# A two-layer graph network: the last 28 of 98 destination blocks take their source rows from a table in SBUF

## The chip, the cores and the metric

The kernel runs on one core of one Trainium2 chip. The metric is the device time of one execution in microseconds (us), the median of several. Engines in the profile: PE is TensorE (PEld its weight loads), DVE is VectorE, ACT is ScalarE, POOL is GpSimd, SP is SyncE (SPq its DMA queue).

## The reference

12500 nodes of 128 features, 212500 directed edges (200000 drawn at random and one self loop for each node), sorted by destination. All in f32.

```python
edge_index = jnp.stack([src, dst])
h = jnp.maximum(_layernorm(x, axis=-1), 0.0)
x = x + relu(h @ w_s + segment_sum((h @ w_n)[src], dst))          # layer 0
h = jnp.maximum(_layernorm(x, axis=-1), 0.0)
# layer 1, on h:
att = sigmoid(h[src] @ W_att[:d] + h[dst] @ W_att[d:] + b_att)
aggregated = segment_sum((h[src] @ W_msg + b_msg) * att, dst)
gi = aggregated @ W_ih.T + b_ih;  gh = h @ W_hh.T + b_hh
r = sigmoid(i_r + h_r);  z = sigmoid(i_z + h_z);  n = tanh(i_n + r * h_n)
h_new = (1 - z) * n + z * h
x = x + gamma * (h_new - mean) * rsqrt(var + BN_EPS) + beta        # mean, var over the nodes
```

The segment sum is moved ahead of w_n: the kernel sums rows of h and multiplies the sum.

## The kernel before

**Blocks, steps and tiles.** The nodes lie in 98 destination blocks of 128. The sorted edges are cut into steps of 17 tiles of 128 edges, one step for each block. Since the edges are sorted and each node has 17 of them on average, tile j of a step can only touch a window of 128 destinations that begins 8 columns further with each j. `agg` holds the sums, features on partitions, nodes in columns.

**One tile.** POOL gathers the source rows of its 128 edges from DRAM by an indirect DMA, one row to a partition (L528 in `gather_tiles`, called by `gathers` and `packed_gathers`). DVE builds `select`, a 128x128 table of zeros and ones, by comparing each edge's destination with the window's columns. PE multiplies rows by select into PSUM (`sums`, L1428), which adds the tile into the step's sums, and DVE adds these to agg (`add_sums`, L956). Rows and select have two buffers, one for each parity of the step.

**Stages.** Layer 0 has three. (1) 18 steps gather rows of the input x and normalise each gathered row, 306 gathers; meanwhile all nodes are normalised once into `h0_table`. (2) 8 steps gather from h0_table, 136 gathers; select is built at L1038. (3) 72 packed steps, 1149 gathers: self loops are taken out of the edge list, so that a step has 16 tiles. The packing is done on the chip for each step: one-hots of the target slot on DVE (`pack_places`, L1202), 34 or so products on PE (L1525), indices and destinations out of PSUM on DVE (`pack_out`, L1210 to L1222). The select of a whole step is one instruction of DVE, 2048 columns wide (`select_packed`, L1243). The self loop's term is added by DVE (`self_sums`). Layer 1 is 98 packed steps, 1564 gathers from `msg_table`, whose rows are the message (128) and the attention's source term. ACT makes the gate (L770), DVE weighs select by it (L1331), 128 columns at a time.

**Work for each node block.** Layer 0: transpose, two products with w_s and w_n (`conv`), residual and statistics (`residual0`), normalising (`norm0`), transpose (`turn_norm`), product with W_msg (`project`, `message0`), and three writes by SP: x1, the transposed h, and the row of msg_table. Layer 1: 8 products of the GRU, sigmoid and tanh on ACT, some vector work. At the end come the batch normalisation, the residual and the output.

**Order.** It is written out by hand. Loops run over pairs of steps; semaphores tie the engines. POOL runs through gathers in order and is held only by an index that isn't ready or a buffer of rows that isn't free.

## Times and profile before

| what | value |
|---|---|
| median of 3 runs | 4232.95 us (4231.87 to 4233.71) |
| span of the profiled execution | 4219.0 us |
| PE busy | 2452.2 us (58%) |
| DVE busy | 2558.4 us (61%) |
| ACT busy | 1040.6 us (25%) |
| POOL busy | 3173.3 us (75%) |
| gathers (indirect DMA of 128 rows) | 3155 |

The span runs from the first to the last record of one profiled execution. The windows by stage split it at 14.54 us (first gather), 626 us (packed steps of layer 0), 2168 us (layer 1) and 4170 us (last gather done). A gather's busy time on POOL is the time in which POOL writes the descriptors of the DMA; the data land about 2.5 us after the issue.

### The profile page before, as it was taken

How to read it: one execution, taken by the hardware profiler on the slowest of the kernel's cores; microseconds unless marked ns; L12 is line 12 of the kernel's file. 1: busy time of each engine (PE TensorE's matmuls, PEld its weight loads, DVE VectorE, ACT ScalarE, POOL GpSimd, SP SyncE). 2: the span in 40 equal slices, each digit the busy share in tenths (PEclk: the TensorE clock that was granted, in tenths of full speed). 3: DMA queues.
4: the chain of work that ended last, by engine and by line, in shares of the span. 5: the costliest groups of instructions: out<-in, count | busy, mean ns of one | idle time of the engine just before them, and what ended most of it. 6: DMA issues, size and time to landing. Idle time of an engine off the chain costs nothing.

```text
span 4219.0 us, 62880 instructions
## 1 busy us (share of the span) xinstructions
PE 2452.2 (58%) x17528; PEld 2127.1 (50%) x17528; DVE 2558.4 (61%) x10227; ACT 1040.6 (25%) x3065; POOL 3173.3 (75%) x3166
## 2 busy tenths in 40 slices
PE   3445446666666666666655555555565566666665
PEld 2344345555555555555545545544554555555554
DVE  5555545555555555555546666666666666666665
ACT  3555100000000000000013333333333333333333
POOL 6777777777777777777767777777777777777774
PEclk8555555555555555555556666666656655555556
DMA  5222222222222222222222222222222222222223
GB/s 132 77 79 74 57 57 59 59 59 59 59 59 59 60 58 59 59 59 59 59 55 65 64 64 64 64 64 65 64 64 64 64 64 64 65 64 64 64 64 99
DMA packets 212909, 275.57 MB, mean 65 GB/s; under 512 B 60677, under 2 KB 162094, under 8 KB 212577
## 3 DMA queue, kind: packets, MB, share of 16 engines
q0 software_dynamic: 100960, 219.78, 21.1%
q1 hardware_dynamic: 111908, 55.32, 4.6%
q8 instruction: 16, 0.26, 0.0%
q14 instruction: 25, 0.20, 0.0%
HBM read 241.97 MB, written 32.89 MB: 65 GB/s over the span
## 4 chain that ended last, share of the span: by engine, by line
POOL 62%; issue 22%; DMA 4%; PE 4%; DVE 4%; ACT 1%; SPq 1%; POOLq 0%; DVEq 0%; ACTq 0%
POOL rows L528 62%; PE ps L1428 4%; DMA rows<-msg_table,idxC 3%; DVE select L1331 1%; ACT gate L770 1%; SPq L426 1%; DVE dstC L1219 1%; DMA out<-rows 0%; ACT rows L629 0%; DMA rows<-in_x,idx 0%; DVE packed_s L1210 0%; DVE idxC L1222 0%; DVE packed_w L1214 0%; DVE moveT L1084 0%; DVE agg L956 0%
## 5 line engine op out<-in xcount | busy, mean ns | idle before, releaser
L1428 PE MATMUL ps<-select,rows 128*128 128x128 f32 x6318 | 1642.9, 420 | 1415.3 <-DVE select L1331 693.8
L1428 PEld LDWEIGHTS ps<-select,rows 128*128 128x128 f32 x6318 | 1329.9, 301 | 1609.0 <-DVE select L1331 731.1
L528 POOL DMA_INDIRECT rows<-msg_table,idxC x1564 | 1525.8, 976 | 494.3 <-issue 477.5
L528 POOL DMA_INDIRECT rows<-h_table,idxC x1149 | 1174.0, 1022 | 350.1 <-issue 349.8
L1202 DVE TENSOR_SCALAR h0s<-offsets,move_c 128x384 bf16<-128x384 bf16 (+2 forms) x3228 | 800.2, 318 | 246.8 <-PE ps L1525 131.8
L770 ACT ACTIVATE gate<-adx,rows 128x128 f32 (+1 forms) x1568 | 543.4, 393 | 1364.0 <-DMA rows<-msg_table,idxC 1364.0
L1331 DVE SCALAR_TENSOR_TENSOR select<-win,dstC,gate 128x128 f32<-128x128 f32 x1568 | 448.2, 347 | 581.8 <-ACT gate L770 574.1
L528 POOL DMA_INDIRECT rows<-in_x,idx x306 | 321.3, 1050 | 110.1 <-issue 91.1
L1525 PEld LDWEIGHTS ps<-values,h0s 128*128 128x128 bf16 x8499 | 314.4, 105 | 126.9 <-DVE h0s L1202 96.4
L1525 PE MATMUL ps<-values,h0s 128*128 128x4 bf16 x8499 | 310.3, 167 | 78.3 <-DVE h0s L1202 76.6
L956 DVE TENSOR_TENSOR agg<-agg,ps 128x248 f32 (+3 forms) x196 | 81.0, 413 | 436.9 <-PE ps L1428 434.0
L618 ACT ACTIVATE row_std<-row_mv,eps 128x1 f32<-128x1 f32 (+2 forms) x152 | 45.1, 296 | 903.0 <-DVE row_mv L977 903.0
L1589 PE MATMUL ps<-agg,w_gates 128*128 (+1 forms) x392 | 138.3, 456 | 89.9 <-DVE agg L956 89.9
L528 POOL DMA_INDIRECT rows<-h_table,idx x136 | 148.5, 1092 | 41.4 <-issue 41.1
L1243 DVE TENSOR_TENSOR select<-dstC,win 128x2048 f32<-128x2048 f32 x72 | 164.0, 2278 | 3.6 <-issue 3.6
L1589 PEld LDWEIGHTS ps<-agg,w_gates 128*128 128x128 f32 x392 | 101.7, 319 | 117.8 <-issue 115.6
L1448 PE MATMUL ps<-weight_s,h0T 128*128 128x128 f32 x196 | 75.0, 485 | 90.7 <-ACT aggs L657 60.2
L629 ACT ACTIVATE rows<-rows,row_shift,row_rstd 128x128 f32<-128x128 f32 x306 | 124.7, 479 | 0.1
L1590 PE MATMUL ps<-h1T,w_gates 128*128 128x128 f32 x392 | 123.4, 418 | 0.0
L672 ACT ACTIVATE adx<-ps,b_all 128x128 f32 (+1 forms) x98 | 36.0, 367 | 313.4 <-PE ps L1464 311.8
L668 ACT ACTIVATE h1T<-ps 128x128 f32<-128x128 f32 x98 | 27.2, 278 | 343.0 <-PE ps L1456 343.0
L973 DVE BATCH_NORM_STATS2 row_stats<-rows 128x6 f32<-128x128 f32 x306 | 69.7, 280 | 67.9 <-DMA rows<-in_x,idx 67.9
(194 smaller groups left out, 2614.1 us busy)
## 6 DMA issues: line engine op xcount, KB each, us to landing
rows<-msg_table,idxC POOLq DMA_INDIRECT x1564, 2.5
rows<-h_table,idxC POOLq DMA_INDIRECT x1149, 2.5
msg_table<-msgb SPq DMA_DIRECT2D x98, 72.0 KB, 1.6
x_rows<-x1b SPq DMA_DIRECT2D x98, 64.0 KB
h1t_blocks<-h1T SPq DMA_DIRECT2D x98, 64.0 KB
h_table<-h0s SPq DMA_DIRECT2D x14, 448.0 KB, 3.0
...
```

What stands on the lines that cost most here:

```text
L528: pool.indirect_dma_start(out=rows[:, par, j, 0:width], out_offset=None, in_=table, in_offset=bass.IndirectOffsetOnAxis(ap=of[:, par, j:j ...
L629: last = nc.scalar.activation(rows[:, par, j, 0:D], rows[:, par, j, 0:D], ACT.Relu, bias=row_shift[:, j + 1:j + 2], scale=row_rstd[:, j + ...
L770: last = nc.scalar.activation(gate[:, j], adx[:, bass.ds(i * P + STRIDE * j, P)], ACT.Sigmoid, bias=rows[:, par, j, D:D + 1])
L956: v.tensor_tensor(to, to, ps_agg[:, par, 0:width], ALU.add).then_inc(sums_added[layer], 1)
L1202: last = v.tensor_scalar(hot[:, s - PACKS[g][0], 0:w], offsets[:, k * P:k * P + w], move_c[:, s:s + 1], None, ALU.is_equal)
L1243: last = v.tensor_tensor(select[:, par, 0:TPC], dstC[:, par, 0:TPC].unsqueeze(2).to_broadcast([P, TPC, P]), win[:, 0:TPC], ALU.is_equal)
L1331: last = v.scalar_tensor_tensor(out=select[:, par, j], in0=win[:, j], scalar=dstC[:, par, j:j + 1], in1=gate[:, j], op0=ALU.is_equal, op1= ...
L1428: return t.matmul(ps_agg[:, par, at:at + P], lhsT=rows[:, par, j, 0:D], rhs=select[:, par, j], start=(j == 0), stop=(j == end - 1), skip_g ...
L1448: t.matmul(ps_c[:, 0:D], lhsT=h0T[:, par], rhs=weight_s[:], start=True, stop=False)
L1525: last = t.matmul(ps_p[:, 4 * to:4 * to + 4], lhsT=hot[:, s - PACKS[g][0], n * P:(n + 1) * P], rhs=values[:, s, :], start=(g == 0 and s == ...
L1589: t.matmul(ps_g1[par][:, g * P:(g + 1) * P], lhsT=w_gates[:, g], rhs=block, start=True, stop=False)
L1590: t.matmul(ps_g1[par][:, g * P:(g + 1) * P], lhsT=w_gates[:, 3 + g], rhs=h1T[:, par], start=False, stop=True)
```

## The change

**Split by blocks.** Blocks 0 to 69 (NP=70) keep the gathers from DRAM, but in their unpacked form in both layers: 70 steps of 17 tiles and one step of 8, 1198 gathers a layer, from h0_table (rows of 128) and msg_table (rows of 132). Packing and self terms are gone. A step is cut into four groups of 4, 4, 4 and 5 tiles; the program is unrolled over these groups, called passes (282 of them have gathers, the layer has up to 292).

**Blocks 70 to 97.** They form NG=14 groups of 256 destinations. `table` holds all 98 blocks of normalised h in SBUF (layer 0), and in layer 1 the rows of msg_table, loaded back by `load_table`. The edges of a group are fetched by two indirect DMAs of 128 rows of 37 edges (L568) and sorted on the chip into NBK=52 buckets of at most 128 slots: a bucket stands for two of the 98 source blocks; the pair that is the group itself has its self loops too and is split over four buckets, by destination. A chunk is 4 buckets in layer 0 (182 chunks) and 3 in layer 1 (252). For each chunk DVE makes one-hots of the source row (`make_o`, two instructions, one for each source block) and of the destination (`make_sel`, or in layer 1 `weigh_chunk` behind ACT's `gate_chunk`). PE multiplies table by one-hot (`gather`, two products for each bucket), ACT copies the result from PSUM (`keep_x`), PE multiplies it by the 256 destinations' one-hots into `ps_acc` (`scatter`), and DVE adds each group to agg (`add_group`). Chunks are spread evenly over passes 12 to 272 (layer 0) and 2 to 268 (layer 1).

**The sort.** One group every 8 passes, over the first 112 passes of layer 0, each step of it in its own pass: `sort_hot`, `sort_scan`, `sort_places`, `sort_rank`, two `sort_half`, `sort_dcol` on DVE, `sort_prefix`, `sort_rows` and `sort_turn` on PE, `keep_sort` on ACT. SP writes the row of source offsets to DRAM (`slo_tab`) and reads it back, broadcast to all partitions, for each chunk (`load_slo`). At pass 116 all engines wait for a flag that says whether every bucket held its edges; if not, the blocks go through the general loop that was there before.

**The start.** All of x is loaded to `table` and normalised there by DVE and ACT (`chunk_stats`, `chunk_shift`, `chunk_norm`) before any gather; SP writes it to h0_table. POOL clears agg.

The core of the diff:

```diff
-            def gathers(i, par, table):
-                pool.wait_ge(idx_ready, i + 1).then_inc(own_waits, 1)
-                gather_tiles(par, idx, TPB, table, D)
-            def packed_gathers(i, par, before, table, width, tiles=TPC):
-                pool.wait_ge(pack_ready, i + (before + 1)).then_inc(own_waits, 1)
-                gather_tiles(par, idxC, tiles, table, width)
+            def gather(layer, v):
+                s, g, j0, j1 = group_tiles(v)
+                if s >= 2:
+                    pool.wait_ge(sums_part[layer][g], s - 1)
+                for j in range(j0, j1):
...
+                            out=rows[:, s % 2, j, 0:D], out_offset=None, in_=h0_table,
...
+            pool.wait_ge(h0_out, 16 * 7)
...
+            def keep_x(layer, n):
+                act.wait_ge(x_done[layer], n + 1)
+                if n > LAG[layer]:
+                    act.wait_ge(scattered[layer], n - LAG[layer])
+                b = len(chunk_buckets(layer, n))
+                nc.scalar.copy(x_of(layer, n)[:, 0:b, :], psx_of(layer, n)[:, 0:b, :]).then_inc(x_kept[layer], 1)
...
-                last = v.tensor_tensor(select[:, par, 0:TPC], dstC[:, par, 0:TPC].unsqueeze(2).to_broadcast(
-                    [P, TPC, P]), win[:, 0:TPC], ALU.is_equal)
+            def select_group(v):
+                s, g, j0, j1 = group_tiles(v)
...
+                v_.tensor_tensor(select[:, j0:j1], of.unsqueeze(2).to_broadcast([P, j1 - j0, P]),
+                                 iota_c[:].unsqueeze(1).to_broadcast([P, j1 - j0, P]), ALU.is_equal
+                                 ).then_inc(sel_ready[0][g], 1)
+            def make_o(layer, n):
...
+                for h in range(2):
+                    last = v_.tensor_tensor(obuf[:, n % 2, h, 0:w], slo_all[:, n % 4, 0:w],
+                                            pcol[:, h:h + 1].to_broadcast([P, w]), ALU.is_equal)
+                last.then_inc(o_ready[layer], 1)
+            def make_sel(n):
...
+                v_.tensor_tensor(sel_of(0, n)[:, 0:len(b)],
+                                 dcol[:, n // CPG[0], b[0]:b[-1] + 1].unsqueeze(2).to_broadcast([P, len(b), GW]),
+                                 iota_d[:].unsqueeze(1).to_broadcast([P, len(b), GW]), ALU.is_equal
+                                 ).then_inc(sel_done[0], 1)
+            def sort_hot(g):
+                own(v_.tensor_tensor(hotb, code_all[:, g].unsqueeze(1).to_broadcast([P, NBK, TW]),
+                                     iota_b[:].unsqueeze(2).to_broadcast([P, NBK, TW]), ALU.is_equal))
+            def sort_scan(g):
...
+                own(v_.tensor_tensor_scan(place.rearrange("p b t -> p (b t)"),
...
+            def sort_places(g):
...
+                own(v_.tensor_tensor(place, place, sort_ends[:, 0:NBK].unsqueeze(2).to_broadcast([P, NBK, TW]),
+                                     ALU.add))
...
+                own(v_.tensor_tensor(place, place, hotb, ALU.mult))
...
+            def sort_rank(g):
+                settle()
+                own(v_.tensor_reduce(rank[:], place.rearrange("p b t -> p t b"), AX.X, ALU.add))
+            def sort_half(g, h):
...
+                own(v_.tensor_tensor(hot_r[:, 0:n], rank[:, t0:t1].unsqueeze(2).to_broadcast([P, n, P]),
+                                     iota_r[:].unsqueeze(1).to_broadcast([P, n, P]), ALU.is_equal))
+                for q, of in enumerate((slo1_all, d1_all)):
+                    last = v_.tensor_tensor(edge_v[:, 0:n, 64 * q:64 * q + NBK],
+                                            hotb[:, :, t0:t1].rearrange("p b t -> p t b"),
+                                            of[:, g, t0:t1].unsqueeze(2).to_broadcast([P, n, NBK]), ALU.mult)
...
+            def gather(layer, n):
...
+                for i, b in enumerate(chunk_buckets(layer, n)):
+                    for h, k in enumerate(bucket_blocks(g, b)):
...
+                        last = t.matmul(to[:, i, :], lhsT=o_hot(n, h, i), rhs=table[:, k, 0:f],
+                                        start=(h == 0), stop=(h == 1))
...
+            def scatter(layer, n):
...
+                for i, b in enumerate(of):
+                    last = t.matmul(ps_acc, lhsT=x_of(layer, n)[:, i, 0:D], rhs=sel_of(layer, n)[:, i],
+                                    start=(b == 0), stop=(b == NBK - 1))
```

In the changed kernel select_group is L1079, weigh_group L1088, add_sums L1099, make_o L1107, make_sel L1116, weigh_chunk L1125, add_group L1132, the sort L1135 to L1183; on PE sums is L1401, gather L1420, scatter L1435. L872 and L1084 of the kernel before turn the edge lists out of PSUM into `dstT` and `moveT`.

**POOL, layer 0, before:** the packed steps' gathers, in a loop over pairs of steps (idxC: packed indices of the source rows).

```order
L528 DMA rows<-h_table,idxC 128x128 x33
L577 UNCONDITIONAL_BRANCH
L577 ISA
L528 DMA rows<-h_table,idxC 128x128 x16
L540 REGISTER_ALU
L528 DMA rows<-h_table,idxC 128x128 x16
L577 REGISTER_ALU
L577 COMPARE_AND_BRANCH
L528 DMA rows<-h_table,idxC 128x128 x28
```

The same place after: behind the clearing of agg and the general loop's body, which is skipped, all gathers of layer 0 stand in a row.

```order
L568 DMA obuf<-dst_tab,rr_i 128x37
L574 MEMSET agg 128x12672
L604 TENSOR_LOAD bad_i
L604 ISA x2
L577 COMPARE_AND_BRANCH
L578 UNCONDITIONAL_BRANCH
L578 ISA
L580 DMA gen_row<-h_table,gen_src 128x128
L578 REGISTER_ALU
L578 COMPARE_AND_BRANCH
L577 UNCONDITIONAL_BRANCH
L592 DMA rows<-h_table,srcT 128x128 x493
```

The gathers are no longer in loops, and 493 stand ahead of the flag's wait at pass 116 (705 behind it).

**DVE, layer 0, before:** the packing of one step (h0s: one-hots), then its select.

```order
L1202 TENSOR_SCALAR h0s<-offsets,move_c 128x256
L1202 TENSOR_SCALAR h0s<-offsets,move_c 128x384 x5
L1025 RECIPROCAL nst<-nst 128x1
L1027 TENSOR_SCALAR hnb<-x1b,nst 128x128
L1202 TENSOR_SCALAR h0s<-offsets,move_c 128x384 x2
L1202 TENSOR_SCALAR h0s<-offsets,move_c 128x256
L1202 TENSOR_SCALAR h0s<-offsets,move_c 128x384 x7
L1202 TENSOR_SCALAR h0s<-offsets,move_c 128x256
L1202 TENSOR_SCALAR h0s<-offsets,move_c 128x128
L1243 TENSOR_TENSOR select<-dstC,win 128x2048
L1034 TENSOR_TENSOR msgb<-ps,b_msg_all 128x129
L956 TENSOR_TENSOR agg<-agg,ps 128x248
```

After, two passes of the sort phase (late: memory of the sort's bins, its one-hots and its products; slo_all: source offsets; dcol: destinations of the slots).

```order
L1107 TENSOR_TENSOR obuf<-slo_all,pcol 128x512 x2
L1116 TENSOR_TENSOR selbuf<-dcol,iota_d 128x1024
L1079 TENSOR_TENSOR select<-dstW,iota_c 128x512
L1099 TENSOR_TENSOR agg<-agg,ps 128x256
L1165 TENSOR_REDUCE rank<-late 128x37
L1132 TENSOR_TENSOR agg<-agg,ps 128x256
L1107 TENSOR_TENSOR obuf<-slo_all,pcol 128x512 x2
L1116 TENSOR_TENSOR selbuf<-dcol,iota_d 128x1024
L1079 TENSOR_TENSOR select<-dstW,iota_c 128x640
L1173 TENSOR_TENSOR late<-rank,iota_r 128x2432
L1176 TENSOR_TENSOR late<-late,slo_all 128x19x52
L1176 TENSOR_TENSOR late<-late,d_all 128x19x52
```

A step's one-hots of 384 columns and its one wide select have become, in each pass, a select of 512 or 640 columns, three one-hots of a chunk, and a part of the sort.

**PE, layer 0, before:** sums and packing products beside the node work.

```order
L1428 MATMUL ps<-select,rows 128x128 x2
L1525 MATMUL ps<-values,h0s 128x4 x18
L1428 MATMUL ps<-select,rows 128x128
L1456 MATMUL ps<-ident,hnb 128x128
L1428 MATMUL ps<-select,rows 128x128 x2
L1525 MATMUL ps<-values,h0s 128x4 x17
L1428 MATMUL ps<-select,rows 128x128
L1463 MATMUL ps<-weight_m,h1T 128x129
L1464 MATMUL ps<-h1T,att_d_all 128x128
L1428 MATMUL ps<-select,rows 128x128 x2
```

After, three passes of the sort phase (obuf and selbuf: the chunk's one-hots; xbuf: the rows taken from the table).

```order
L1401 MATMUL ps<-select,rows 128x128 x5
L1485 MATMUL ps<-weight_m,h1T 128x130
L1464 MATMUL ps<-ident,table 128x128
L1401 MATMUL ps<-select,rows 128x128 x4
L1420 MATMUL ps<-table,obuf 128x128 x8
L1435 MATMUL ps<-selbuf,xbuf 128x256 x4
L1401 MATMUL ps<-select,rows 128x128 x4
L1450 MATMUL ps<-late 116x128 x19
L1420 MATMUL ps<-table,obuf 128x128 x8
L1435 MATMUL ps<-selbuf,xbuf 128x256 x4
```

The small products of the packing have given way to twelve of a chunk (eight from the table, four of 256 columns) and the sort's 19 or 18 of 128 columns.

## Rows read from the trace of the kernel before

**Rows 1.** The page: span, and the chain that ended last by engine
```profile
span 4219.0 us, 62880 instructions
...
POOL 62%; issue 22%; DMA 4%; PE 4%; DVE 4%; ACT 1%; SPq 1%; POOLq 0%; DVEq 0%; ACTq 0%
```

**Rows 2.** Windows: stretch, us, busy of PE, PEld, DVE, ACT, POOL, PEclk, DMA, GB/s
```profile
14.54:436.00 421.46, 188.94 (x777) 161.09 (x777) 242.50 (x1189) 215.13 (x579) 322.00 (x307) 0.63 0.32 85
...
626.00:2150.00 1524.00, 972.04 (x6597) 803.40 (x6598) 855.00 (x3298) 135.67 (x432) 1173.96 (x1149) 0.51 0.22 59
...
2168.00:4170.00 2002.00, 1164.14 (x9459) 1054.94 (x9460) 1324.76 (x5392) 642.51 (x1945) 1525.77 (x1564) 0.62 0.26 64
4170.00:4219.00 49.00, 21.60 (x145) 19.15 (x144) 26.95 (x48) 20.78 (x31) 0.00 (x0) 0.74 0.48 138
```

**Rows 3.** Timeline of POOL, gathers: start us, us, what [idle before <-releaser]
```profile
14.54 1.44 POOL L528 DMA_INDIRECT rows<-in_x,idx  x1 [10.73 <-DVE idx L839]
...
2148.93 0.94 POOL L528 DMA_INDIRECT rows<-h_table,idxC  x1 [0.30 <-issue]
2167.94 0.95 POOL L528 DMA_INDIRECT rows<-msg_table,idxC  x1 [18.07 <-issue]
...
4151.20 0.94 POOL L528 DMA_INDIRECT rows<-msg_table,idxC  x1 [0.30 <-issue]
...
4169.03 0.94 POOL L528 DMA_INDIRECT rows<-msg_table,idxC  x1 [0.30 <-issue]
```

**Rows 4.** Lines by form: name, shapes xcount | busy us, mean ns | idle before
```profile
L1331 DVE SCALAR_TENSOR_TENSOR select<-win,dstC,gate 128x128 f32<-128x128 f32 x1568 | 448.2, 347 | 581.8 <-ACT gate L770 574.1
...
L1243 DVE TENSOR_TENSOR select<-dstC,win 128x2048 f32<-128x2048 f32 x72 | 164.0, 2278 | 3.6 <-issue 3.6
...
L1300 DVE TENSOR_TENSOR tmp<-tmp,rz 128x128 f32<-128x128 f32 x98 | 28.6, 292 | 3.4
...
L994 DVE BATCH_NORM_STATS2 chunk_stats<-adx 128x6 f32 x98 | 20.2, 277 | 0.0
...
L1377 DVE TENSOR_TENSOR rows<-ps,adx 128x896 f32<-128x896 f32 x14 | 15.0, 1089 | 9.4 <-DMA out<-rows 6.0 <-PE ps L1622 3.4
...
L1084 DVE TENSOR_TENSOR moveT<-ps,dstT 128x392 bf16<-128x392 f32 x4 | 7.3, 1820 | 3.7 <-PE ps L1505 3.7
...
L872 DVE TENSOR_SCALAR dstT<-ps,flags 128x392 f32<-128x392 f32 x4 | 3.3, 895 | 1.2 <-PE ps L1390 1.2
```

**Rows 5.** Timeline: gathers beside a reduction and beside a wide instruction
```profile
19.82 0.94 POOL L528 DMA_INDIRECT rows<-in_x,idx  x1 [0.30 <-issue]
19.82 2.41 DVE L854 TENSOR_REDUCE flags<-agg 98x1 f32<-98x2176 f32 x1
...
709.27 2.28 DVE L1243 TENSOR_TENSOR select<-dstC,win 128x2048 f32<-128x2048 f32 x1
...
710.31 2.06 POOL L528 DMA_INDIRECT rows<-h_table,idxC  x1 [0.30 <-issue]
...
3200.72 1.14 DVE L1331 SCALAR_TENSOR_TENSOR select<-win,dstC,gate 128x128 f32<-128x128 f32 x4
```

**Rows 6.** Timeline of PE: the same eight passes over four tiles, twice
```profile
3205.79 1.16 PE L1428 MATMUL ps<-select,rows 128*128 128x128 f32 x8 [1.76 <-DVE select L1331]
...
3211.07 2.07 PE L1428 MATMUL ps<-select,rows 128*128 128x128 f32 x8 [2.77 <-DVE select L1331]
```

**Rows 7.** Windows: PE busy (first) and granted clock in shorter stretches
```profile
60.00:65.00 5.00, 5.00 (x26) 4.88 (x25) 0.36 (x3) 4.06 (x12) 0.36 (x1) 1.00 0.69 180
...
1000.00:1500.00 500.00, 319.78 (x2184) 263.95 (x2182) 279.23 (x1072) 43.97 (x140) 385.13 (x378) 0.51 0.22 59
...
3264.00:3268.00 4.00, 2.35 (x34) 2.15 (x32) 2.84 (x13) 1.33 (x5) 3.09 (x4) 1.00 0.21 51
4195.00:4205.00 10.00, 8.26 (x68) 6.99 (x65) 7.93 (x8) 9.51 (x10) 0.00 (x0) 1.00 0.94 278
```

**Rows 8.** Timeline of the SP queue at the start: the loads of x
```profile
3.63 26.01 SPq L426 DMA_DIRECT2D adx<-in_x  x14
```

2260 lines of the change are left out of this document (1125 added, 1135 removed).

## The prediction

> **What bounds the kernel now.** I read the chain of work that ended last first, then the windows by stage, then POOL's timeline. The chain is 62% POOL's gathers and 22% issue [rows 1], the issue being mostly the 0.30 us that POOL spends between two of them. The stages say the same: 1149 gathers in the 1524 us of layer 0's packed part (1.33 us each) and 1564 in the 2002 us of layer 1 (1.28 us each) [rows 2]. A gather that nothing disturbs takes 0.94 us behind 0.30 us of issue, so the next starts 1.25 us later [rows 3]. PE is busy for 972 of 1524 us, DVE for 855 [rows 2]; both wait for gathered rows. So time is the number of gathers by their pitch, plus three ends: 14.5 us ahead of the first gather, 18.07 us between the layers, and 49 us behind the last [rows 2, 3].
>
> **What lengthens a gather.** A gather beside a wide reduction keeps its 0.94 us. One that starts 1.04 us into the 2.28 us vector instruction of L1243 takes 2.06 us: it ends 0.82 us after that instruction does [rows 5]. The difference that matters is that L1243 reads two SBUF tensors. I price this hold, for a DVE instruction of L us with two SBUF inputs: (L-0.12)^2/2.5 us where L is below 1.25, and L-0.74 where it is longer (a start anywhere in the 1.25 us pitch; the 0.12 is 0.94 less 0.82). For L1243 it gives 1.54, and the row shows 1.12, so the price is, if anything, high. The page "SBUF — State Buffer" of the Trainium skill (section "Who interferes with whom") says that a vector instruction with two SBUF inputs and a GpSimd instruction that reads SBUF exclude one another for a whole instruction. By that rule, which these rows agree with, the change's new vector work lengthens the gathers that are left.
>
> **Gathers removed.** 70 blocks of 17 tiles and one step of 8 are 1198 gathers a layer, 2396 in place of 3155. At 1.25 us that is 1498 us a layer.
>
> **Vector durations.** Two inputs from SBUF, f32: 292 ns at 128 columns and 2278 at 2048 [rows 4], so 1.034 ns a column: 512 columns 0.69, 640 0.82, 1024 1.22, 1924 2.15, 2432 2.67, 2304 2.54 us. Scalar-tensor-tensor back to back: four in 1.14 us [rows 5], 0.285 at 128 columns and, by the same slope, 0.42 at 256; the 384 columns of layer 1's one-hots 0.56.
>
> **Layer 0, DVE.** Each pass u builds one select: 212 of 0.69 and 70 of 0.82 (204 us). Each of 182 chunks takes two one-hots of 0.69 and one of 1.22 (473 us). The 98 nodes keep about 2.1 us each (206), the window sums 30. Each of 14 sorts: four instructions over 1924 columns (8.6 with the scan taken as one of them), two comparisons (5.2), a reduction and four products that read the sorted bins across their rows, and some 3.5 of small ones and waits. Reading or writing across rows is in the trace: 392 columns take 895 ns at L872, where 896 dense columns from PSUM take 1089, so about two cycles a column; L1084, which reads, writes and narrows across rows, takes 1820, about four [rows 4]. I take two cycles, since the products write dense rows: the reduction 4.2, the products 2.2, 2.2, 2.1 and 2.1. A sort is then 30 us, and with four cycles and a scan of two cycles a column 44. DVE's sum in layer 0 is 1330 us, which fits under POOL on average. It isn't even: the 14 sorts lie in the first 112 of 288 passes. There eight passes cost DVE 5.8 + 0.8 + 4.2 + 14.6 + 30 = 55 us, and it also waits at residual0 for PE's conv of the same pass, which stands behind that pass's chunk; I put 5 to 10 us on that.
>
> **Layer 0, POOL.** Holds: 212 selects at 0.13 and 70 at 0.20 (42 us), 182 chunks at 2 x 0.13 + 0.48 (135), and 14 sorts at 15 (four at 1.41, 1.93, 1.80, four products at 1.4): 210. So 1498 + 387 = 1885 us. In the sort phase that is 62.8 us for eight passes, against DVE's 60 to 65; two engines that need the same time and wait for one another lose some more. I add 60 there, 5 us in each of 12 rounds, and 30 for the rest of the layer. Layer 0: 1975 us. Its bounds are 1498 (holds cost nothing) and 2155 (the 44 us sort: 14 x 14 more on DVE less what POOL's slack takes).
>
> **Layer 1, DVE and POOL.** 1198 weighings at 0.285 hold a gather for 0.01 each, 504 one-hots of 0.56 for 0.076, 728 weighings of 0.42 for 0.035, small ones 9: 85 us. DVE itself has 341 + 280 + 306 + 245 for nodes + 30 = 1200 us, POOL 1498 + 85 = 1583. I add 80 for waits along gate, weighing and matmul, where PE is not always at full clock. Layer 1: 1663.
>
> **PE.** Eight passes over four tiles take 1.16 us at one clock and 2.07 at the other [rows 6]; with the load of the last tile taken off, 0.24 and 0.445 us for a product of 128 columns. I take a 256-column product as two. Layer 0 has 1198 + 182 x 16 + 98 x 5 = 4600 of them: 1113 us at 2.4 GHz, 2047 at 1.2. Layer 1 has 1198 + 2912 + 588 = 4700: 1128 or 2090. So PE fits beneath POOL at 2.4 GHz and not at 1.2. PE busy throughout has the full clock at 60 us; 83% busy has it too at the end; 59% has it around 3264; 64% busy over 500 us in the packed steps has 0.51, that is 1.2 GHz [rows 7]. In the new kernel PE would have 60 to 72% work at full clock, but at half clock it has a backlog and is busy without a gap, the state that raised the clock in the rows. I take it as mostly 2.4 GHz.
>
> **The ends.** No gather can start before every block is normalised and h0_table written. The loads of x are issued until 29.6 us [rows 8]. I let DVE count edges till 40, ten more than the last of those loads; 98 statistics at 0.277 [rows 4] are 27, seven rounds of small and scaling operations 4 us each, the last write 7: first gather at 102 (70 to 140). The boundary's 18 us become 25, since the last block's chain also writes ad_row; the tail stays near 50. Where 28 indirect DMAs of edge rows and the clearing of agg lie on POOL, the normalising covers them.
>
> **Sum.** 102 + 1975 + 25 + 1663 + 50 = 3815 us of span. The median 4232.95 is 14 us above the profiled span of 4219.0, so **3830 us**, 9.5% less.
>
> **Rivals.** *The floor:* the holds and the sort cost almost nothing, as the 1.12 for 1.54 of L1243 hints at a little; 102 + 1498 + 25 + 1498 + 50 + 14 is 3190, with a tenth of the holds and of the waits 3260. *A heavier sort:* four cycles a column and a slow scan, 3830 + 180 = 4010. *PE bound (slower):* PE's work at 1.2 GHz takes the place of the gathers as the limit. This ends on the other side: 102 + 2047 + 25 + 2090 + 50 + 14 = 4328, and with waits in it some 4450. It decides from a mean pass of 7.17 us (4219 less 177 of ends, over 564 passes), where POOL needs 5.3 to 7.9 and PE at 1.2 GHz 7.3. For it speak the packed steps at 0.51; against it that those steps had gaps that PE at half clock would not have here. The page "TensorE: Matmul & The Clock Gate" (section "Loop structure matters more than you think") of the Trainium skill says that matmuls in bursts with waits for data between them run at the lower clock. By that rule, with PE waiting for gathers, this rival would come out. *The change doesn't do what it says:* were an edge group larger than 4736 or a bucket than 128, the last 28 blocks would go through the general loop, many milliseconds. Counted on the reference's inputs, the largest group is 4457 edges and the largest bucket 119.
>
> **How the numbers follow.** Forecast 0.58; heavier sort 0.14; floor 0.10; PE bound 0.17; general loop 0.01. Faster by over 0.2% (about what a measurement of this kernel can tell from no change): 0.58 + 0.14 + 0.10, less 0.02 for cases between, 0.80; same 0.02; slower 0.18. The range leaves out the floor and the worse part of PE bound: 3450 to 4400.
>
> **What would show it.** First gather near 102. Gathers of 0.94 us that become 1.2 to 3 beside L1079, L1107, L1116 and the sort's lines, with a mean near 1.28 in layer 0 and 1.02 in layer 1. Eight passes of the sort phase in 65 to 70 us, later ones in 50. PE's clock above 0.8 in both layers. Wrong would be: gathers at 0.94 beside L1116; POOL waiting for PE's L1401 for much of a layer; a sort's products well over 2.2 us.

## The result, and the profile after

The changed kernel takes 3913.26 us (median of 4 runs, 3911.72 to 3922.53) against 4233.33 us; the ratio is 0.9247 with a 95% interval of 0.9234 to 0.926, 7.5% less. The forecast was 3830 us (9.5% less) with a range of 3450 to 4400: the direction and the range held, the time came out 83 us higher. That it isn't further off is in part luck, since two misses of opposite sign partly cancel, as the table by stage shows. The profiled execution has a span of 3920.0 us, so the sum of 3815 us missed the span by 105.

The windows of the changed kernel by stage, with the columns of [rows 2]: start, layer 0 up to pass 116, the wait for the flag there, the rest of layer 0, the boundary, layer 1, the tail.

```profile
0.00:108.60 108.60, 10.54 (x46) 7.93 (x46) 92.68 (x282) 30.36 (x78) 39.55 (x41) 1.00 0.61 161
108.60:1024.20 915.60, 526.59 (x3350) 490.47 (x3351) 666.16 (x781) 65.63 (x170) 692.95 (x493) 0.77 0.34 54
1024.20:1051.20 27.00, 22.91 (x166) 21.35 (x165) 16.14 (x39) 4.06 (x11) 0.04 (x1) 0.98 0.38 37
1051.20:2008.30 957.10, 723.33 (x4600) 661.23 (x4599) 489.56 (x1028) 116.11 (x318) 742.56 (x705) 0.88 0.66 83
2008.30:2038.70 30.40, 7.05 (x24) 5.03 (x23) 3.48 (x15) 1.41 (x5) 0.06 (x2) 0.50 0.13 19
2038.70:3867.40 1828.70, 1323.29 (x7897) 1218.55 (x7898) 1030.45 (x3081) 836.68 (x2459) 1373.83 (x1198) 0.84 0.33 74
3867.40:3920.00 52.60, 22.02 (x143) 20.17 (x142) 25.05 (x41) 20.67 (x30) 0.01 (x1) 0.69 0.60 170
```

Beside the forecast:

| stage | forecast, us | measured, us |
|---|---|---|
| to the first gather | 102 | 108.6 |
| layer 0 | 1975 | 1899.7 |
| boundary | 25 | 30.4 |
| layer 1 | 1663 | 1828.7 |
| tail | 50 | 52.6 |

Layer 1 is the miss, 166 us too long; layer 0 was forecast 75 us too long. The page's chain, which answers to [rows 1], no longer runs through POOL:

```profile
span 3920.0 us, 48070 instructions
...
PE 23%; DVE 11%; ACT 9%; issue 4%; POOL 1%; DMA 1%; POOLq 0%; DVEq 0%; SPq 0%; ACTq 0%
PE ps L1435 8%; PE ps L1420 5%; PE ps L1401 5%; ACT select L748 4%; DVE select L1088 4%; DVE selbuf L1125 3%; ACT selbuf L759 3%; DVE obuf L1107 3%; PE ps L1541 2%; PE ps L1542 2%; POOL rows L597 1%; DVE late L1282 1%; PE ps L1544 1%; PE ps
```

POOL was 62% of the chain and is 1%. Now the chain goes back and forth between PE, DVE and ACT. The lines of the page on the gathers of layer 0 and layer 1 and on the chunk's scatter, and the DVE lines by form (columns as in [rows 4]):

```profile
L592 POOL DMA_INDIRECT rows<-h_table,srcT x1198 | 1435.6, 1198 | 490.5 <-issue 407.8
L597 POOL DMA_INDIRECT rows<-msg_table,srcT x1198 | 1373.9, 1147 | 485.2 <-issue 372.6
L1435 PE MATMUL ps<-selbuf,xbuf 128*128 128x256 f32 x2912 | 845.5, 437 | 430.3 <-DVE selbuf L1125 411.9
```
```profile
L1107 DVE TENSOR_TENSOR obuf<-slo_all,pcol 128x512 f32<-128x512 bf16 x364 | 234.1, 684 | 13.3 <-PE ps L1420 13.1 <-issue 0.2
L1116 DVE TENSOR_TENSOR selbuf<-dcol,iota_d 128x1024 f32<-128x1024 f32 x182 | 222.3, 1222 | 2.9 <-PE ps L1435 2.9
L1079 DVE TENSOR_TENSOR select<-dstW,iota_c 128x512 f32<-128x512 f32 x207 | 140.3, 683 | 4.3 <-issue 4.3
L1140 DVE TENSOR_TENSOR_SCAN late<-ones,late 128x1924 bf16<-128x1924 f32 x14 | 58.3, 4166 | 0.5
L1165 DVE TENSOR_REDUCE rank<-late 128x37 f32<-128x1924 bf16 x14 | 53.8, 3845 | 0.0
L1173 DVE TENSOR_TENSOR late<-rank,iota_r 128x2432 bf16<-128x2432 f32 x14 | 37.6, 2683 | 0.0
L1155 DVE TENSOR_TENSOR late<-late,sort_ends 128x1924 bf16<-128x1924 bf16 x14 | 30.3, 2162 | 0.5
L1159 DVE TENSOR_TENSOR late<-late 128x1924 bf16<-128x1924 bf16 x14 | 16.2, 1156 | 0.6
L1176 DVE TENSOR_TENSOR late<-late,slo_all 128x988 bf16<-128x988 bf16 x14 | 28.6, 2043 | 0.0
```

A gather takes 1.198 us in the mean in layer 0 and 1.147 in layer 1, where 0.94 is undisturbed. Without 1198 x 0.94 = 1126 us the busy times leave holds of some 309 us in layer 0 and 248 in layer 1 (308 and 246 added up gather by gather). The idle time beyond 0.30 us a gather, which is waiting, is 100 us in layer 0 (27 of them for the flag) and 91 in layer 1; the boundary is left out. With 1198 x 1.244 = 1490 us these make 1898 and 1829 us: each layer is split into three parts, gathers undisturbed, holds, waits. The split says where POOL's time went, not what it would be worth to take a part away.

Where a hold is long in layer 1, three series of DVE instructions follow one another without a gap. The timeline (start us, us, then the instruction):

```profile
2893.85 1.39 DVE L1088 SCALAR_TENSOR_TENSOR select<-iota_c,dstW,select 128x128 f32<-128x128 f32 x5
2893.86 3.13 POOL L597 DMA_INDIRECT rows<-msg_table,srcT  x1 [0.30 <-issue]
2895.16 1.02 DVE L1107 TENSOR_TENSOR obuf<-slo_all,pcol 128x384 f32<-128x384 bf16 x2
2896.09 1.27 DVE L1125 SCALAR_TENSOR_TENSOR selbuf<-iota_d,dcol,selbuf 128x256 f32<-128x256 f32 x3
```

The gather that starts with L1088 at 2893.86 is over at 2896.99, 0.81 us after L1107's end at 2896.18. It wasn't let in between the five weighings, nor between them and L1107; it was let in between L1107 and L1125. And what PE and DVE wait for in the profile of waits (us in total, times, longest):

```profile
DVE late L1282 <- ACT late L730: 557.1, 95, 7.6
PE ps L1435 <- DVE selbuf L1125: 411.9, 124, 5.0
DVE select L1088 <- ACT select L748: 244.6, 88, 22.7
POOL rows L597 <- PE ps L1401: 112.6, 74, 5.6
```

DVE stands 557 us at mix1 (L1282), the first instruction of a pass with a node block, for ACT's sigmoids. Behind it are queued the weighing of the pass's tiles and chunk, and PE's scatter (L1435) waits 412 us for that weighing. POOL waits for PE in 74 places.

### The profile page after: what moved, and what is told of

The parts are those of the page before. It is cut to its first block and busy times, and to the rows that moved or that the text cites. A ratio compares the mean times of both kernels' runs of the same rounds, so it can differ in the third digit from the quotient of the medians.

```text
span 3920.0 us, 48070 instructions
## 1 busy us (share of the span) xinstructions
PE 2635.7 (67%) x16220; PEld 2424.7 (62%) x16220; DVE 2323.5 (59%) x5265; ACT 1074.9 (27%) x3071; POOL 2849.0 (73%) x2436
## 3 DMA queue, kind: packets, MB, share of 16 engines
q8 instruction: 132, 2.16, 0.2%
## 5 line engine op out<-in xcount | busy, mean ns | idle before, releaser
L592 POOL DMA_INDIRECT rows<-h_table,srcT x1198 | 1435.6, 1198 | 490.5 <-issue 407.8
L597 POOL DMA_INDIRECT rows<-msg_table,srcT x1198 | 1373.9, 1147 | 485.2 <-issue 372.6
L1435 PE MATMUL ps<-selbuf,xbuf 128*128 128x256 f32 x2912 | 845.5, 437 | 430.3 <-DVE selbuf L1125 411.9
L1435 PEld LDWEIGHTS ps<-selbuf,xbuf 128*128 128x128 f32 x2912 | 596.8, 218 | 529.9 <-issue 447.7
L1401 PE MATMUL ps<-select,rows 128*128 128x128 f32 x4792 | 742.5, 308 | 269.3 <-DMA rows<-h_table,srcT 209.0
L1401 PEld LDWEIGHTS ps<-select,rows 128*128 128x128 f32 x4792 | 707.3, 222 | 311.5 <-DMA rows<-h_table,srcT 227.9
L1420 PE MATMUL ps<-table,obuf 128*128 128x128 f32 (+1 forms) x5824 | 815.1, 297 | 4.3 <-DVE obuf L1107 4.3
L1420 PEld LDWEIGHTS ps<-table,obuf 128*128 128x128 f32 x5824 | 780.8, 214 | 6.1 <-DVE obuf L1107 5.7
L1107 DVE TENSOR_TENSOR obuf<-slo_all,pcol 128x384 f32<-128x384 bf16 (+2 forms) x868 | 482.9, 597 | 13.3 <-PE ps L1420 13.1
L1088 DVE SCALAR_TENSOR_TENSOR select<-iota_c,dstW,select 128x128 f32<-128x128 f32 x1173 | 331.6, 345 | 234.1 <-ACT select L748 234.0
L748 ACT ACTIVATE select<-late,rows 128x128 f32<-128x128 f32 x1198 | 375.6, 389 | 24.2 <-DMA rows<-msg_table,srcT 24.2
L1282 DVE SCALAR_TENSOR_TENSOR late<-ps,b_cols,late 128x128 f32<-128x128 f32 x98 | 34.3, 350 | 557.1 <-ACT late L730 557.1
L1125 DVE SCALAR_TENSOR_TENSOR selbuf<-iota_d,dcol,selbuf 128x256 f32<-128x256 f32 x728 | 308.5, 476 | 4.0 <-ACT selbuf L759 4.0
L1116 DVE TENSOR_TENSOR selbuf<-dcol,iota_d 128x1024 f32<-128x1024 f32 x182 | 222.3, 1222 | 2.9 <-PE ps L1435 2.9
L1079 DVE TENSOR_TENSOR select<-dstW,iota_c 128x512 f32<-128x512 f32 (+1 forms) x276 | 196.9, 717 | 4.3 <-issue 4.3
```

What stands on the lines that cost most here:

```text
L592: pool.indirect_dma_start(out=rows[:, s % 2, j, 0:D], out_offset=None, in_=h0_table, in_offset=bass.IndirectOffsetOnAxis(ap=srcT[:, s, j:j ...
L597: pool.indirect_dma_start(out=rows[:, s % 2, j, :], out_offset=None, in_=msg_table, in_offset=bass.IndirectOffsetOnAxis(ap=srcT[:, s, j:j ...
L748: last = nc.scalar.activation(select[:, j], adw_step[:, s % 2, STRIDE * j:STRIDE * j + P], ACT.Sigmoid, bias=rows[:, s % 2, j, D:D + 1])
L1088: last = v_.scalar_tensor_tensor(out=select[:, j], in0=iota_c[:], scalar=of, in1=select[:, j], op0=ALU.is_equal, op1=ALU.mult)
L1107: last = v_.tensor_tensor(obuf[:, n % 2, h, 0:w], slo_all[:, n % 4, 0:w], pcol[:, h:h + 1].to_broadcast([P, w]), ALU.is_equal)
L1116: v_.tensor_tensor(sel_of(0, n)[:, 0:len(b)], dcol[:, n // CPG[0], b[0]:b[-1] + 1].unsqueeze(2).to_broadcast([P, len(b), GW]), iota_d[:].u ...
```

## The experiments

All are the changed kernel with the edit shown. "Holds" and "waits" are POOL's busy time beyond 0.94 us and its idle time beyond 0.30 us for each gather, added up over the layer from POOL's timeline. A layer runs from its first gather to the end of its last. The kernel before took 4225 to 4233 us beside the different runs, so a few us between two kernels say nothing.

| kernel | median, us | layer 0 | layer 1 | holds, waits in layer 1 |
|---|---|---|---|---|
| the change | 3913.26 | 1900 | 1829 | 246, 91 |
| seam | 3909.28 | 1902 | 1824 | 68, 268 |
| o_scalar | 3872.07 | 1914 | 1768 | 92, 186 |
| all_scalar | 3814.07 | 1851 | 1765 | 82, 192 |
| light_sort | 3663.92 | 1648 | 1829 | 244, 94 |
| pe_twice2 | 4040.98 | 1949 | 1903 | 94, 318 |
| mix_late | 3858.64 | 1899 | 1772 | 162, 119 |
| order | 3818.65 | 1901 | 1725 | 232, 1 |
| order_o | 3784.2 | 1923 | 1677 | 103, 83 |
| order_pe | 3893.49 | 1954 | 1762 | 157, 115 |
| best1 | 3695.18 | 1804 | 1710 | 100, 119 |
| best2 | 3649.33 | 1789 | 1667 | 104, 72 |
| best2_ng15 | 3690.76 | 1782 | 1671 | 107, 115 |

**Are the holds the DVE instructions with two SBUF tensors?**

```diff
-                    last = v_.tensor_tensor(obuf[:, n % 2, h, 0:w], slo_all[:, n % 4, 0:w],
-                                            pcol[:, h:h + 1].to_broadcast([P, w]), ALU.is_equal)
+                    last = v_.tensor_scalar(obuf[:, n % 2, h, 0:w], slo_all[:, n % 4, 0:w],
+                                            pcol[:, h:h + 1], None, ALU.is_equal)
```

> The source one-hots (make_o, L1107) are made by a tensor-scalar instruction, one SBUF tensor and a column scalar, in place of one with two SBUF tensors. Theory H (a DVE instruction with two SBUF tensors keeps a gather waiting until it or the series it is in has ended): the gathers that were released at the end of L1107 lose their wait, so layer 1's time beyond 0.94 us a gather goes from 246 us to 90 to 130, layer 0's from 308 to 230 to 280, and the time is 3720 to 3790 us. Rival W (long gathers come from memory or the queue, and DVE only runs beside them): gathers stay as they are, 3890 to 3920 us. Rival P (PE and its waits set layer 1's pace): the gathers get shorter, POOL waits for L1401 instead, 3850 to 3913 us.

Measured: 3872.07 us (3871.3 to 3882.26), ratio to before 0.9162 (0.9147 to 0.9177). Layer 1's gathers, by the page of this kernel:

```profile
L597 POOL DMA_INDIRECT rows<-msg_table,srcT x1198 | 1219.3, 1018 | 576.9 <-issue 366.1
```

Holds fell from 246 to 92 us, within what theory H gave. The time did not: 41 us, since waiting for L1401 went from 112.6 to 210.8 us, as rival P said. Layer 0's holds rose a little (308 to 335), against H's 230 to 280: POOL met L1116 more often. Behind pass 116 holds rose from 80 to 102 us, and that stretch from 957 to 979 us.

The edit does a second thing, which matters for layer 1: it makes DVE's work there shorter. One source one-hot of 384 columns goes from 549 to 435 ns, some 54 us over 476 of them (first the changed kernel, then this one):

```profile
L1107 DVE TENSOR_TENSOR obuf<-slo_all,pcol 128x384 f32<-128x384 bf16 x476 | 242.0, 549 | 0.0
L1107 DVE TENSOR_SCALAR obuf<-slo_all,pcol 128x384 f32<-128x384 bf16 x476 | 186.9, 435 | 0.0
```

So the 60 us that layer 1 gained aren't shown to be the worth of the holds; the run named seam below takes more of them away without shortening DVE's work, and gains 5 us in layer 1.

The same for layer 0's select and destination one-hots, on top of o_scalar's edit:

```diff
-                v_.tensor_tensor(select[:, j0:j1], of.unsqueeze(2).to_broadcast([P, j1 - j0, P]),
-                                 iota_c[:].unsqueeze(1).to_broadcast([P, j1 - j0, P]), ALU.is_equal
-                                 ).then_inc(sel_ready[0][g], 1)
+                for j in range(j0, j1):
+                    last = v_.tensor_scalar(select[:, j], iota_c[:], of[:, j - j0:j - j0 + 1], None, ALU.is_equal)
+                last.then_inc(sel_ready[0][g], 1)
...
+                for i, q in enumerate(b):
+                    last = v_.tensor_scalar(sel_of(0, n)[:, i], iota_d[:], dcol[:, n // CPG[0], q:q + 1],
+                                            None, ALU.is_equal)
+                last.then_inc(sel_done[0], 1)
```

> Source one-hots (L1107), layer 0's select (L1079) and its destination one-hots (L1116) all by tensor-scalar instructions, one for each tile or bucket; layer 1's weighing still has two SBUF tensors. Theory H: layer 0's excess over 0.94 us a gather falls from 308 us to about 160 (the sort's part stays), layer 1's to 90 to 130; 3620 to 3720 us. Rival W: no change of the gathers, 3890 to 3920. Rival P: layer 0 gains less than half of its 150, 3750 or more.

Measured: 3814.07 us (3808.16 to 3817.08), ratio 0.902 (0.9005 to 0.9035), a miss by 94 us of the upper end of theory H and where rival P had it. Behind pass 116 the gathers are nearly undisturbed (26 us of holds in 705, for 80), and that stretch went from 957 to 904 us: 53 us of holds less, 53 us of time less, with DVE busy for 483 us in place of 490. POOL hardly waits there, and the holds pay in full. In the sort phase waits rose from 73 to 108 us while holds fell from 229 to 196, and nothing was gained.

**What does the sort cost?** Each wide instruction of the sort on 4 of 52 buckets or 2 of 19 columns. This kernel leaves out most of the sort, so the sums of the last 28 blocks are not the reference's, and its flag is always zero:

```diff
-                own(v_.tensor_tensor(hotb, code_all[:, g].unsqueeze(1).to_broadcast([P, NBK, TW]),
-                                     iota_b[:].unsqueeze(2).to_broadcast([P, NBK, TW]), ALU.is_equal))
+                own(v_.tensor_tensor(hotb[:, 0:4], code_all[:, g].unsqueeze(1).to_broadcast([P, 4, TW]),
+                                     iota_b[:, 0:4].unsqueeze(2).to_broadcast([P, 4, TW]), ALU.is_equal))
...
-                own(v_.tensor_reduce(rank[:], place.rearrange("p b t -> p t b"), AX.X, ALU.add))
+                own(v_.tensor_reduce(rank[:], place[:, 0:4].rearrange("p b t -> p t b"), AX.X, ALU.add))
```

> The sort's eight wide DVE instructions work on 4 of 52 buckets (or 2 of 19 columns) in place of all; order, waits, copies and PE's products stay, so the output isn't the reference's, and the flag for the general loop is forced to zero. My sum gave a sort 30 us of DVE and 15 us of holds and took the sort phase as bound by POOL with holds and by DVE together: the first 116 passes fall from 65 us for eight to 46 to 50, like the later ones, 220 to 260 us in all, 3655 to 3700 us. Rival: the phase is set by PE's and the node work's waits, and the sort fits in gaps: under 100 us, 3810 or more.

Measured: 3663.92 us, ratio 0.8663 (0.8646 to 0.868); 249 us, as expected. The windows of this kernel up to pass 116 and behind it:

```profile
108.30:788.70 680.40, 508.03 (x3513) 468.38 (x3513) 367.71 (x819) 69.70 (x181) 530.41 (x493) 0.88 0.47 74
789.90:1756.00 966.10, 723.28 (x4597) 660.97 (x4596) 489.42 (x1028) 116.13 (x318) 751.49 (x705) 0.88 0.62 82
```

680 us in place of 916, and the wait at the flag is gone as well (27 us to 1). DVE's busy time there fell by 298 us and the layer by 252. Of POOL's holds 163 us went, of its waits 73. So the sort is on the path in the sort phase, and it is the sort on DVE, not the flag, that costs the 27 us. The run takes the sort's time on DVE and its holds away together, and doesn't tell them apart.

**Has PE room?**

```diff
+                        if h == 0:
+                            t.matmul(to[:, i, :], lhsT=o_hot(n, h, i), rhs=table[:, k, 0:f], start=True, stop=True)
                         last = t.matmul(to[:, i, :], lhsT=o_hot(n, h, i), rhs=table[:, k, 0:f],
                                         start=(h == 0), stop=(h == 1))
```

> The first of the two products of each bucket on the table (L1420) is issued twice, as a group of its own that is then overwritten: 1456 products more over both layers at about 0.24 us, 350 us of PE at full clock; the output stays the reference's. Forecast's view (PE has room under POOL): the time grows by less than 120 us, 3913 to 4030. Rival P (PE bound): by 300 us or more, 4210 to 4280, or still more if the clock falls. The 92 us in layer 1 in which POOL waited for L1401 say that something of P holds there; then layer 1 takes most of the growth.

Measured: 4040.98 us, ratio 0.9557 (0.9538 to 0.9576): 128 us for 350 us of products, just above the bound of 120 and far from the 300 of a PE that is the limit. Layer 0 took 49, layer 1 74. Layer 1's POOL line shows how it grew:

```profile
L597 POOL DMA_INDIRECT rows<-msg_table,srcT x1198 | 1221.6, 1020 | 713.0 <-issue 364.2
```

The waits for PE tripled (112.6 to 348.9) and the holds went from 248 to 96: a POOL that waits more collides less. Holds and waits are not terms that add.

**What makes PE late in layer 1?** First, mix1 from the front to the end of DVE's pass:

```diff
             for u in range(UEND[1]):
-                if (m := at(1, u, 1)) is not None:
-                    mix1(m)
                 if 0 <= u - 1 < VEND:
                     weigh_group(u - 1)
...
+                if (m := at(1, u, 1)) is not None:
+                    mix1(m)
                 if (m := at(1, u, 2)) is not None:
                     update1(m)
```

> Only mix1 (L1282, L1285) is moved, from the front of DVE's pass to its end, in layer 1. In the changed kernel DVE waits 551 us there for ACT's sigmoids of the node, with the weighing of tiles and chunks queued behind, and PE's scatter waits 412 us for that weighing. Theory S (this stall, handed on from DVE to PE to POOL, is what holds layer 1 beside the port): DVE's wait at L1282 falls below 150 us, POOL's wait for L1401 from 92 us to under 30, 3825 to 3870 us. Rival: the node's work is not what PE waits for in the end (the waits move to L1088 or to L1435), under 20 us, 3895 or more.

Measured: 3858.64 us (3854.67 to 3864.69), ratio 0.9127 (0.9112 to 0.9143), in the range of theory S. DVE's wait at L1282 fell to 4.3 us in layer 1. But the rival's sign came too: most of that wait moved to L1088, which waits for ACT's gates of the tiles, 244.6 us before the move.

```profile
DVE select L1088 <- ACT select L748: 724.6, 235, 22.4
```

S had said that POOL's wait for PE would fall below 30 us, and it didn't: waits rose from 91 to 119 us, and the holds went down by 84. PE still waited 332 us for L1125. So the move was worth what was expected, but the stall was for the most part not removed, it came later in the pass, and it was not the whole of PE's lateness. In layer 1 PE was busy for 1262 us in place of 1323, at a clock of 0.88 in place of 0.84; how much of the 57 us is this and how much the order itself, no run here separates.

Second, the chunk's weighing ahead of the next chunk's source one-hots:

```diff
                     if n == 0:
                         make_o(1, 0)
-                    if n + 1 < NCHUNK[1]:
-                        make_o(1, n + 1)
                     if n >= 2:
                         weigh_chunk(n - 2)
+                    if n + 1 < NCHUNK[1]:
+                        make_o(1, n + 1)
```

> In layer 1 the chunk's weighing (L1125) stands ahead of the source one-hots (L1107) in DVE's pass, so the series L1088, L1107, L1125 becomes L1088, L1125, L1107. Same instructions. Theory: scalar-tensor-tensor instructions of a series let a gather in between them, the two tensor-tensor instructions of L1107 don't, and the gathers that start at the seam of L1125 and L1088 and are released only after L1107 (42 with 2.14 us more each) lose most of it: excess of layer 1 from 246 to 130 to 190 us, 3850 to 3890. Rival: a series is one hold whatever it is made of: excess stays at 220 to 270, 3900 to 3925.

Measured: 3818.65 us (3810.62 to 3820.28), ratio 0.9032 (0.9017 to 0.9047). The time beat the expectation and the reason for it was wrong. The rows of layer 1:

```profile
L597 POOL DMA_INDIRECT rows<-msg_table,srcT x1198 | 1360.3, 1135 | 387.3 <-issue 383.4
L1435 PE MATMUL ps<-selbuf,xbuf 128*128 128x256 f32 x2912 | 797.9, 418 | 343.1 <-DVE selbuf L1125 325.8 <-DVE agg L1132 10.7 <-issue 5.3
```

The holds are as before (1360.3 us busy for 1373.9). What went is the wait for PE, 112.6 to 4.0 us: PE's scatter now waits 326 us for the weighing in place of 412, because 1.02 us of one-hots no longer stand ahead of it. PE's busy time in layer 1 went from 1323 to 1264 us as well, at a clock of 0.87 for 0.84.

**Does a hold end at a seam, and what is it worth?** A memset of one column ahead of each of L1107's two instructions:

```diff
                 for h in range(2):
+                    v_.memset(seam[:, (2 * n + h) % 16:(2 * n + h) % 16 + 1], 0.0)
                     last = v_.tensor_tensor(obuf[:, n % 2, h, 0:w], slo_all[:, n % 4, 0:w],
```

> The changed kernel with a memset of one column (no SBUF source, about 0.06 us) ahead of each of the two tensor-tensor instructions of L1107, in both layers; nothing else. In the changed kernel a gather that starts in the first of the two ends 0.82 us after the second, and 57 gathers of layer 1 that start in L1125 or L1088 are released only at the end of L1107. Theory: the port is handed over only where the series of two-tensor instructions has a gap or an instruction without two tensors, so the memset lets the gather in: excess of layer 1 from 246 to 120 to 180 us; of the time 20 to 60 us, 3855 to 3895, since part of it turns into waiting for PE. Rival: a memset is no gap, the hold runs on over it: excess 230 to 270, 3910 to 3930 us, the longer for 868 memsets.

Measured: 3909.28 us (3903.88 to 3917.16), ratio 0.9239 (0.9223 to 0.9254), the same time as the change. The line of layer 1's gathers (here L598; sums are L1403) and a gather at such a seam:

```profile
L598 POOL DMA_INDIRECT rows<-msg_table,srcT x1198 | 1193.3, 996 | 652.8 <-issue 354.7
```
```profile
2911.11 0.55 DVE L1109 TENSOR_TENSOR obuf<-slo_all,pcol 128x384 f32<-128x384 bf16 x1
2911.13 0.06 DVE L1108 MEMSET seam<- 128x1 f32 x1
2911.23 1.25 POOL L598 DMA_INDIRECT rows<-msg_table,srcT  x1 [0.30 <-issue]
2911.59 0.55 DVE L1109 TENSOR_TENSOR obuf<-slo_all,pcol 128x384 f32<-128x384 bf16 x1
```

The gather that starts in the first of the two instructions ends at 2912.48, 0.82 us after the first instruction's end at 2911.66, while the second runs until 2912.14; in the changed kernel such a gather waited for both. Gathers over 1.5 us in layer 1 fell from 173 to 2, and holds from 246 to 68 us, further than I had expected. The time fell by 4 us, where the theory had 20 to 60. This is the clearest result of the study: 178 us of holds came off POOL in layer 1, and all of it turned into waiting for PE (91 to 268 us). DVE's work was not lengthened by the memsets (busy 1035 us in layer 1 for 1030). In layer 1 of the changed kernel the holds cost nothing. In the sort phase of layer 0 the memsets took 27 of 230 us of holds away, waits rose by 26 us, and the stretch took 915 us for 916.

**Do the two add up?** The order of L1125 and L1107 with o_scalar's edit, and with pe_twice2's:

> The run named order (3818.65 us; layer 1 has 232 us beyond 0.94 us a gather, and 4 us of waiting for PE) with the source one-hots by tensor-scalar instructions. The same edit took 155 us of holds from layer 1 of the changed kernel and gained 60 there, since POOL then waited 94 us more for PE. Theory: holds and PE's lateness cover one another, and where PE isn't late the holds pay in full: layer 1 shorter by 100 to 150, 3690 to 3740 us. Rival: PE comes to be waited for again whatever the order, 3780 or more.

> The run named order with the first product of each bucket issued twice, as in pe_twice2, which cost the changed kernel 128 us, 49 of them in layer 0 and 75 in layer 1. Theory: the new order gave PE slack by starting its scatter earlier, so layer 1 grows by 50 us at most, 3860 to 3920 us. Rival: the order helped by other means (fewer collisions at the port), and PE's added work costs 75 or more there, 3940 or more.

order_o: 3784.2 us, ratio 0.8949 (0.8933 to 0.8965). 130 us of holds went and 82 us of waits came; layer 1 gained 48. The rival was right: with the holds off, POOL waits for PE again, at a layer 1 of 1677 us, though DVE's one-hots had become shorter too. order_pe: 3893.49 us, ratio 0.9214 (0.9177 to 0.9252). The same 175 us of PE that cost layer 1 74 us cost 37 here, so the order did give PE slack.

**A version that beats both.** best1 has all_scalar, mix_late, and in layer 0 message0 at the end of the pass and sort_dcol a pass later; best2 adds order.

```diff
                 g, part = divmod(u, SORT_EVERY)
+                if 0 < g <= NG and part == 0:
+                    sort_dcol(g - 1)
...
-                    if part == 7:
-                        sort_dcol(g)
...
+                if (m := at(0, u, 3)) is not None:
+                    message0(m)
                 if (m := at(0, u, 1)) is not None:
                     residual0(m)
```

> All one-hots by tensor-scalar instructions (as in all_scalar, 3814 us), mix1 at the end of the pass, and in layer 0 message0 at the end of the pass and sort_dcol one pass later, each moved behind DVE work that doesn't depend on PE. Theory H with S: in all_scalar POOL waits 192 us in layer 1 for PE; 100 to 160 of it go, and 30 to 80 in layer 0, where DVE waits 211 us in the sort phase at L1210, L1191 and L1183: 3590 to 3690 us. If the stalls aren't the cause: 3780 or more.

> best1 with the chunk's weighing ahead of the source one-hots in layer 1, as in the run named order. In best1 POOL waits 119 us in layer 1 for L1401 beside 100 us of holds; in the run named order that wait was gone. If DVE's weighing is what PE's scatter needs first, the wait goes here too: layer 1 from 1710 to 1600 to 1630 us, 3580 to 3620 us. If the two moves (mix1 to the end, weighing to the front) give the same gain twice: 3680 or more.

best1: 3695.18 us, ratio 0.8732 (0.8708 to 0.8755), 5 us above the range. best2: 3649.33 us (3635.74 to 3652.88), ratio 0.863 (0.8608 to 0.8652), 264 us less than the change and 13.7% less than before; it missed its 3580 to 3620. Layer 1 is 1667 us where I had expected 1600 to 1630:

```profile
L592 POOL DMA_INDIRECT rows<-h_table,srcT x1198 | 1394.1, 1164 | 421.7 <-issue 414.2
L597 POOL DMA_INDIRECT rows<-msg_table,srcT x1198 | 1231.7, 1028 | 463.4 <-issue 374.3
DVE select L1088 <- ACT select L748: 689.6, 242, 21.7
```

Layer 0's wait for PE is nearly gone (7.5 us). In layer 1 DVE's wait stands at L1088, for ACT's gates of the tiles (L748), as it already did in mix_late.

With 15 groups and 68 blocks (NG = 15, chunks to passes 266 and 272, the sort's rank laid in a free part of xbuf):

> best2 with 15 groups of 256 on the table and 68 blocks by gathers from DRAM in place of 14 and 70, and chunks spread to passes 266 and 272. POOL loses 34 gathers a layer, 42 us each layer; DVE and PE get 13 and 18 chunks more, and a fifteenth sort with its 15 us of holds. If POOL sets the pace in both layers: 40 to 70 us less than best2. If DVE and PE have come up to it: within 20 us of best2 or slower.

3690.76 us, ratio 0.8741 (0.8726 to 0.8756), 41 us more than best2. The 34 gathers less of layer 1 are 42 us, and its waits are 43 us more (72 to 115). In layer 0 the gathers less are worth 42 us too, and it is only 7 us shorter: waits are 75 us where best2 has 31. So 84 us less of gathers made the two layers 3 us shorter, the rest going into waits. The loss itself lies behind the last gather, in the tails of best2 and of this kernel:

```profile
3592.60:3645.40 52.80, 23.22 (x145) 20.62 (x144) 25.16 (x42) 20.55 (x30) 0.00 (x0) 0.73 0.64 183
3589.20:3680.40 91.20, 49.24 (x278) 45.20 (x278) 45.05 (x107) 35.31 (x73) 0.00 (x0) 0.76 0.54 147
```

The tail is 38 us longer, of the 35 us between the two profiled executions. Products of the chunks (L1420, L1435) still run until 3616.9 us, 28 us behind the last gather: with two blocks less the gathers end earlier, and the chunks were spread to pass 272 in place of 268. Whether 15 groups with chunks that end earlier would beat best2 was not tried.

## Why the prediction was right or wrong, point by point

- **What bounds before, gathers removed, undisturbed pitch.** Right. 2396 gathers are left, and one that nothing disturbs still starts 1.244 us behind the last (1.25 in the sum). That the three parts of a layer add up to its time shows nothing, since they are defined so.
- **Vector durations.** Right to 2%: 0.684 for 0.69 (512 columns), 1.222 for 1.22 (1024), 2.68 for 2.67 (2432), 2.16 for 2.15 (1924).
- **The sort at 30 us of DVE, at two cycles a column where it goes across rows.** Right: 2.15 + 4.17 + 2.16 + 1.16 + 3.85 + 2.68 + 2.55 + 2 x 2.04 + 2 x 1.94 and 1.4 of small ones are 28.1 us. Two parts were off and partly cancel: the scan is 4.17 us, 2.17 ns a column, which I had reckoned at one cycle; L1159, both inputs and the output dense bf16, takes 1.16, half of L1155. The rival of 44 us fell.
- **Layer 0, POOL.** Right in mechanism, 75 us too long. Holds were priced at 387 us and are 308; given to the DVE line that a gather overlaps most, 64 us at L1079 for 42, 62 at the chunk's one-hots for 135, 181 at the sort's lines for 210. The price was high already in the kernel before: the 72 gathers that start in L1243 are held 1.12 us each in the mean, where the formula gives 1.54. Waits were put at 90 and are 100, but not where they were put: the 30 us behind pass 116 didn't come, and 27 us at the flag did, which the sum didn't have. Eight passes of the sort phase take 65.0 us (942.6 us for 116 passes, the flag's wait within) for 65 to 70, later ones 46 for 50. That the sort is on the path is shown by light_sort, 249 us.
- **Layer 1, DVE and POOL. This is the step that failed**: "Layer 1: 1663", as 1498 of gathers, 85 of holds and 80 of waits. The first fault is the price of holds, 85 us where 248 were measured; with 91 for 80 of waits and 1490 for 1498 of gathers that is the whole miss, in the terms of the sum. I had priced each instruction by itself ("hold a gather for 0.01 each"); on the chip a gather that starts in L1088 or in the first instruction of L1107 is held up to the end of L1107 where they follow without a gap, up to 2.2 us. 228 gathers started in L1088 and were held 149 us in all, 103 in the first instruction of L1107 (73 us); 82 started in L1125 and were held 3 us. The second fault is the more instructive: this price doesn't matter here. Taking 178 us of it away (seam) moved the time by 4 us. What did move layer 1 is the order of work on DVE: mix1 at the front of the pass (mix_late, 57 us of layer 1) and one-hots ahead of the weighing that PE needs (order, 104 us). That PE, ACT and DVE wait for one another there in a ring is read from the waits; the length of the ring was not worked out. I had put "80 for waits along gate, weighing and matmul" on top of POOL's sum, where the waits should have been a sum of their own, to be compared with POOL's.
- **PE beneath POOL at 2.4 GHz.** The granted clock is 0.77, 0.88 and 0.84 in the three large windows, so mostly the full one, as taken, though not above 0.8 in the sort phase. PE bound as a rival (4328 to 4450 us) didn't come. Something of it did: behind a wait of 2.58 us at 2907.11, six products of L1435 took 2.90 us at a granted clock of 0.50 (1.2 GHz), and behind none they took 1.46 at 1.00 (2.4 GHz), as the following lines show. This is common in layer 1: of 237 such sets of six, the 119 with no wait ahead took 1.46 us each at 1.00, and the 90 behind waits of 3 us and more took 2.66 us each at 0.56. In the run named order only 16 sets have such waits. So a late weighing costs PE twice, the wait and slower products behind it; the forecast had only a word on it, and no run here held the clock to say what it is worth. The Trainium skill, "TensorE: Matmul & The Clock Gate", section "Loop structure matters more than you think", says that a loop with a long wait for a DMA ahead of every matmul leaves the matmuls running cold, at the lower clock; by that rule, the trace agrees for these products (their wait is for DVE) and not for the layer as a whole. Order raised layer 1's clock from 0.84 to 0.87, best2 to 0.91.

```profile
2900.61 1.46 PE L1435 MATMUL ps<-selbuf,xbuf 128*128 128x256 f32 x6
2907.11 2.90 PE L1435 MATMUL ps<-selbuf,xbuf 128*128 128x256 f32 x6 [2.58 <-DVE selbuf L1125]
```

- **The floor.** It held that holds cost almost nothing. In layer 1 this is so, for a reason that it didn't have; in layer 0 behind pass 116 they cost in full (all_scalar, 53 us for 53).
- **The ends.** 108.6 for 102, 30.4 for 25, 52.6 for 50. The indirect DMAs of the edge rows and the clearing of agg were under the normalising, as said.
- **The sum.** +6.6, -75, +5, +166, +3 make the 105 us.
- What is open: whether layer 0's sort phase in best2 (851 us for 493 gathers, 231 us of them holds) is bound by holds or by DVE. In the changed kernel, where POOL waited 73 us in that phase, 27 us less of holds gained nothing (seam); best2 has 7 us of such waits left, and no run took the holds away from it and left DVE's time. Open is also what the clock of PE is worth in layer 1.
